# Windowed attention of a transformer layer: two heads per step, scores issued two steps ahead

## The edit

A step now holds both heads of a pair (A and B) for one block of 128 queries, so 128 steps take the place of 256. TensorE's order is given by a list: the scores of steps 0 and 1, and then for each step its transposes, its output matmuls and the scores of two steps later. Scores have a buffer for each head and parity, and the two outputs one buffer each in place of two. The six transposes of a step go to one PSUM tile; VectorE takes all four copies out of it, the two of 16 partitions as well, which ScalarE had copied. ScalarE evicts both outputs of a step behind its output matmuls, and then comes to the next step's exponentials. The number of matmuls and the data that they work on are the same.

```diff
+            pA_bf = [ea(nc.sbuf_tensor(f"pA_bf{i}", [128, 272], BF16)) for i in range(2)]
+            pB_bf = [ea(nc.sbuf_tensor(f"pB_bf{i}", [128, 272], BF16)) for i in range(2)]
+            pt_sb = [ea(nc.sbuf_tensor(f"pt_sb{i}", [128, 512], BF16)) for i in range(2)]
+            pts_sb = [ea(nc.sbuf_tensor(f"pts_sb{i}", [NS, 256], BF16)) for i in range(2)]
...
+            rcA = [ea(nc.sbuf_tensor(f"rcA{i}", [128, 1], F32)) for i in range(2)]
+            rcB = [ea(nc.sbuf_tensor(f"rcB{i}", [128, 1], F32)) for i in range(2)]
...
+            pairs = [(c, qt) for c in range(16) for qt in range(NT_OWN)]
+            NP3 = len(pairs)
...
+            tseq = []
+            tseq.append(("sc", 0))
+            tseq.append(("sc", 1))
+            for i in range(NP3):
+                tseq.append(("tp", i))
+                tseq.append(("av", i))
+                if i + 2 < NP3:
+                    tseq.append(("sc", i + 2))
...
+            def p3_emit_scores(t, i):
+                c, qt = pairs[i]
+                for hh in range(2):
                     h = 2 * c + hh
                     po = hh * 64
                     qsl = q_f[po:po + 64, c, qt * 128:(qt + 1) * 128]
                     ksl = k_f[po:po + 64, c, qt * 128:qt * 128 + 256]
-                    ps = ps_s[i % 2]
-                    if i >= 2:
-                        ctx.wait(t, "SS", ss_ex[i - 2])
-                    t.matmul(ps[:], id_bf[:], masks_bf[:, qt, :], start=True, stop=False)
-                    t.matmul(ps[:, 0:NS], qsl, sinkt_bf[po:po + 64, h * NS:(h + 1) * NS],
+                    ps = (psA if hh == 0 else psB)[i % 2]
+                    t.matmul(ps[:], id_bf[:], masks_bf[:, qt, :],
+                             start=True, stop=False)
+                    t.matmul(ps[:, 0:NS], qsl,
+                             sinkt_bf[po:po + 64, h * NS:(h + 1) * NS],
                              start=False, stop=False)
-                    ctx.inc(t.matmul(ps[:, NS:272], qsl, ksl, start=False, stop=True),
-                            "TS")
-                    ctx.wait(t, "VS", vs_nm[i])
-                    if i >= 2:
-                        ctx.wait(t, "VS", vs_pt[i - 2])
-                        ctx.wait(t, "SS", ss_pt[i - 2])
-                    pb = p_bf[i % 2]
-                    t.transpose(ps_t[i % 2][:, 0:128], pb[:, NS:NS + 128], id_bf[:])
-                    t.transpose(ps_t[i % 2][:, 128:256], pb[:, NS + 128:NS + 256], id_bf[:])
-                    ctx.inc(t.transpose(ps_t2[i % 2][:], pb[:, 0:NS], id_bf[:]), "TS")
-                    ctx.wait(t, "VS", vs_pt[i])
-                    ctx.wait(t, "SS", ss_pt[i])
-                    if i >= 2:
-                        ctx.wait(t, "SS", ss_oe[i - 2])
-                    pav = ps_o[i % 2]
+                    ins = t.matmul(ps[:, NS:272], qsl, ksl, start=False, stop=True)
+                ctx.inc(ins, "TS")
+
+            def p3_emit_tp(t, i):
+                ctx.wait(t, "VS", vs_nm[i])
+                if i >= 2:
+                    ctx.wait(t, "VS", vs_pt[i - 2])
+                pt = ps_tp[i % 2]
+                pa, pb = pA_bf[i % 2], pB_bf[i % 2]
+                t.transpose(pt[:, 0:128], pa[:, NS:NS + 128], id_bf[:])
+                t.transpose(pt[:, 128:256], pa[:, NS + 128:NS + 256], id_bf[:])
+                t.transpose(pt[0:NS, 256:384], pa[:, 0:NS], id_bf[:])
+                t.transpose(pt[:, 384:512], pb[:, NS:NS + 128], id_bf[:])
+                t.transpose(pt[:, 512:640], pb[:, NS + 128:NS + 256], id_bf[:])
+                ins = t.transpose(pt[0:NS, 640:768], pb[:, 0:NS], id_bf[:])
+                ctx.inc(ins, "TS")
+
+            def p3_emit_av(t, i):
+                c, qt = pairs[i]
+                ctx.wait(t, "VS", vs_pt[i])
+                if i >= 1:
+                    ctx.wait(t, "SS", ss_oe[i - 1])
+                for hh in range(2):
+                    h = 2 * c + hh
+                    pav = ps_oA if hh == 0 else ps_oB
+                    co = hh * 256
                     t.matmul(pav[:], v_t[:, qt, h * 64:(h + 1) * 64],
-                             pt_sb[i % 2][:, 0:128], start=True, stop=False)
+                             pt_sb[i % 2][:, co:co + 128], start=True, stop=False)
                     t.matmul(pav[:], v_t[:, qt + 1, h * 64:(h + 1) * 64],
-                             pt_sb[i % 2][:, 128:256], start=False, stop=False)
-                    ctx.inc(t.matmul(pav[:], sinkn_bf[:, h * 64:(h + 1) * 64],
-                                     pts_sb[i % 2][:], start=False, stop=True), "TS")
+                             pt_sb[i % 2][:, co + 128:co + 256], start=False, stop=False)
+                    ins = t.matmul(pav[:], sinkn_bf[:, h * 64:(h + 1) * 64],
+                                   pts_sb[i % 2][:, hh * 128:hh * 128 + 128],
+                                   start=False, stop=True)
+                ctx.inc(ins, "TS")
+
+            def p3_tensor(t):
+                MS.wait_all(t)
+                for kind, i in tseq:
+                    if kind == "sc":
+                        if i >= 2:
+                            ctx.wait(t, "SS", ss_ex[i - 2])
+                        p3_emit_scores(t, i)
+                    elif kind == "tp":
+                        p3_emit_tp(t, i)
+                    else:
+                        p3_emit_av(t, i)
 
             def p3_vector(v):
-                for i, (c, hh, qt) in enumerate(iters):
+                for i in range(NP3):
                     ctx.wait(v, "TS", ts_sc[i])
-                    ctx.inc(v.reduce_max(nmax[i % 2][:], ps_s[i % 2][:], axis=AX,
+                    v.reduce_max(nmA[i % 2][:], psA[i % 2][:], axis=AX, negate=True)
+                    ctx.inc(v.reduce_max(nmB[i % 2][:], psB[i % 2][:], axis=AX,
                                          negate=True), "VS")
                     ctx.wait(v, "SS", ss_ex[i])
-                    v.reciprocal(rcp[i % 2][:], rsum[i % 2][:])
+                    v.reciprocal(rcA[i % 2][:], rsA[i % 2][:])
+                    v.reciprocal(rcB[i % 2][:], rsB[i % 2][:])
                     v.drain()
-                    ctx.inc(v.tensor_scalar_mul(p_bf[i % 2][:], p_bf[i % 2][:],
-                                                rcp[i % 2][:]), "VS")
+                    v.tensor_scalar_mul(pA_bf[i % 2][:], pA_bf[i % 2][:], rcA[i % 2][:])
+                    ctx.inc(v.tensor_scalar_mul(pB_bf[i % 2][:], pB_bf[i % 2][:],
+                                                rcB[i % 2][:]), "VS")
                     ctx.wait(v, "TS", ts_tp[i])
-                    ctx.inc(v.tensor_copy(pt_sb[i % 2][:], ps_t[i % 2][:]), "VS")
+                    v.tensor_copy(pt_sb[i % 2][:, 0:256], ps_tp[i % 2][:, 0:256])
+                    v.tensor_copy(pt_sb[i % 2][:, 256:512], ps_tp[i % 2][:, 384:640])
+                    v.tensor_copy(pts_sb[i % 2][:, 0:128], ps_tp[i % 2][0:NS, 256:384])
+                    ctx.inc(v.tensor_copy(pts_sb[i % 2][:, 128:256],
+                                          ps_tp[i % 2][0:NS, 640:768]), "VS")
 
             def p3_scalar(sc):
-                for i, (c, hh, qt) in enumerate(iters):
+                for i in range(NP3):
+                    c, qt = pairs[i]
                     ctx.wait(sc, "VS", vs_mx[i])
                     if i >= 2:
                         ctx.wait(sc, "TS", ts_tp[i - 2])
-                    ctx.inc(sc.activation(p_bf[i % 2][:], ps_s[i % 2][:], AF.Exp,
-                                          bias=nmax[i % 2][:], scale=1.0,
-                                          accum_out=rsum[i % 2][:]), "SS")
-                    ctx.wait(sc, "TS", ts_tp[i])
-                    ctx.inc(sc.copy(pts_sb[i % 2][:], ps_t2[i % 2][:]), "SS")
+                    sc.activation(pA_bf[i % 2][:], psA[i % 2][:], AF.Exp,
+                                  bias=nmA[i % 2][:], scale=1.0,
+                                  accum_out=rsA[i % 2][:])
+                    ctx.inc(sc.activation(pB_bf[i % 2][:], psB[i % 2][:], AF.Exp,
+                                          bias=nmB[i % 2][:], scale=1.0,
+                                          accum_out=rsB[i % 2][:]), "SS")
                     ctx.wait(sc, "TS", ts_av[i])
-                    if hh == 0 and qt == 0 and c >= 2:
+                    if qt == 0 and c >= 2:
                         OS.wait(sc, ostok[c - 2])
-                    ctx.inc(sc.activation(o_buf[c % 2][hh * 64:hh * 64 + 64,
-                                                       qt * 128:(qt + 1) * 128],
-                                          ps_o[i % 2][:], AF.Copy), "SS")
+                    sc.activation(o_buf[c % 2][0:64, qt * 128:(qt + 1) * 128],
+                                  ps_oA[:], AF.Copy)
+                    ctx.inc(sc.activation(o_buf[c % 2][64:128, qt * 128:(qt + 1) * 128],
+                                          ps_oB[:], AF.Copy), "SS")
 
             def p3_sync(s):
                 for c in range(16):
-                    last_i = c * 16 + 15
```

(62 more changed lines are left out.)

## The program it belongs to

```python
xn = _layernorm(x, axis=-1)
...
q, k = (_rope(q), _rope(k))
...
s_band = jnp.einsum('bhnqd,bhnkd->bhnqk', Qb, Kband) * scale
s_band = jnp.where(mask, s_band, -jnp.inf)
s_sink = jnp.einsum('bhnqd,hsd->bhnqs', Qb, sinks) * scale
p = jax.nn.softmax(jnp.concatenate([s_sink, s_band], axis=-1), axis=-1)
O = jnp.einsum('bhnqs,hsd->bhnqd', p[..., :S], sinks) + jnp.einsum('bhnqk,bhnkd->bhnqd', p[..., S:], Vband)
...
s = y @ Wo.T + bo
...
g = _silu(_L0_ffn_ref(xn, L0_ffn_w_gate_up, L0_ffn_w_down))
x = x + s * g
```

## The kernel as it stood

| | before |
|---|---|
| device time, median of 2 | 3586.4 us (3583.79 to 3589.02) |
| profiled execution: its own time | 3602.81 us |
| profiled execution: span of the slowest core (core 5) | 3601.3 us |
| TensorE matmul, busy share of the span | 69% |
| VectorE / ScalarE, busy share of the span | 23% / 17% |
| granted TensorE clock, mean of the span, cores | 0.788 to 0.791 |

### Profiler output for the unedited kernel

One profiled execution on the slowest core, in us unless ns is written; L12 is line 12 of the kernel. 1 busy time (PEld: TensorE's weight loads), 2 busy tenths in 40 slices (PEclk: granted clock), 3 DMA queues, 4 the chain that ended last, 5 costly groups with the idle time before them and its releaser, 6 DMA issues.

```text
span 3601.3 us, 35063 instructions; the slowest of 8 cores (3544.2 to 3601.3 us)
## 1 busy us (share of the span) xinstructions
PE 2476.1 (69%) x11816; PEld 1126.5 (31%) x11816; DVE 831.6 (23%) x2033; ACT 617.7 (17%) x1618; POOL 136.8 (4%) x259
## 2 busy tenths in 40 slices
PE   2477669833333333333333899999999999999797
PEld 1133226611111111111111344444444444444343
DVE  4343330022222222222222021212120212020224
ACT  3343332122222222222222100000000000000010
POOL 0000000000000000000000000000001010101000
PEclk9998889955555555555555899999999999999896
DMA  2332232300000000000000453535344453535245
GB/s 95 66 53 41 35 53 36 44 3 3 3 4 3 3 4 6 3 3 3 4 3 3 73 94 55 86 59 82 65 77 74 67 85 57 95 57 101 88 72 174
DMA packets 50761, 174.19 MB, mean 48 GB/s; under 512 B 9872, under 2 KB 11040, under 8 KB 46368
## 3 DMA queue, kind: packets, MB, share of 16 engines
q0 software_dynamic: 41616, 135.04, 22.8%
q1 hardware_dynamic: 8976, 36.91, 3.0%
HBM read 294.36 MB, written 12.58 MB: 85 GB/s over the span
## 4 chain that ended last, share of the span: by engine, by line
PE 55%; DVE 14%; issue 10%; ACT 9%; DMA 9%; DVEq 1%; POOL 1%; ACTq 0%; SPq 0%; POOLq 0%
PE ps_d L725 13%; PE ps_g L699 9%; PE ps_u L711 9%; DMA wd_ib<-wd_pack 6%; ACT p_bf L574 4%; PE ps_v L424 4%; DVE nmax L559 3%; PE ps_qk L355 3%; PE ps_s L863 3%; PE ps_s L531 2%; DVE p_bf L564 2%; DVE pt_sb L567 2%; PE ps_o L549 2%; PE ps_t L541 2%; PE ps_o L553 2%
## 5 line engine op out<-in xcount | busy, mean ns | idle before, releaser
L725 PE MATMUL ps_d<-h_ib,wd_ib 128*128 128x512 bf16 x2048 | 459.2, 388 | 45.3 <-DMA wd_ib<-wd_pack 45.3
L541 PE MATMUL ps_t<-id_bf,p_bf 128*128 128x128 bf16 x256 | 67.8, 265 | 590.0 <-DVE p_bf L564 590.0
L699 PE MATMUL ps_g<-xn_f,gbuf 128*128 128x512 bf16 x2048 | 464.2, 380 | 10.0 <-DMA gbuf<-wgu_pack 10.0
L711 PE MATMUL ps_u<-xn_f,ubuf 128*128 128x512 bf16 x2048 | 462.9, 379 | 0.0
L355 PE MATMUL ps_qk<-xn_f,wbuf 128*128 128x512 bf16 (+1 forms) x1280 | 284.8, 381 | 122.1 <-DVE k_f L393 75.0
L725 PEld LDWEIGHTS ps_d<-h_ib,wd_ib 128*128 128x128 bf16 x2048 | 203.6, 100 | 300.8 <-issue 70.1
L740 ACT ACTIVATE tg<-ps_g 128x512 f32<-128x512 f32 x128 | 76.5, 598 | 1244.9 <-PE ps_g L699 1244.9
L699 PEld LDWEIGHTS ps_g<-xn_f,gbuf 128*128 128x128 bf16 x2048 | 200.6, 98 | 252.7 <-issue 12.0
L711 PEld LDWEIGHTS ps_u<-xn_f,ubuf 128*128 128x128 bf16 x2048 | 200.4, 98 | 241.6
L750 DVE TENSOR_TENSOR h_ib<-tg,ps_u 128x512 bf16<-128x512 f32 x128 | 88.0, 688 | 809.9 <-PE ps_u L711 809.9
L559 DVE TENSOR_REDUCE nmax<-ps_s 128x1 f32<-128x272 f32 x256 | 113.1, 442 | 618.3 <-PE ps_s L534 618.3
(11 more groups left out here) (78 smaller groups left out, 1937.9 us busy)
## 6 DMA issues: line engine op xcount, KB each, us to landing
gbuf<-wgu_pack POOLq DMA_DIRECT2D x64, 512.0 KB, 5.9
ubuf<-wgu_pack POOLq DMA_DIRECT2D x64, 512.0 KB, 5.9
wd_ib<-wd_pack POOLq DMA_DIRECT2D x64, 512.0 KB, 18.7
u_buf<-u_ext SPq DMA_DIRECT2D x17, 1024.0 KB, 7.6
wbuf<-wqkv_pack POOLq DMA_DIRECT2D x32, 512.0 KB, 5.2
vbuf<-v_pack POOLq DMA_DIRECT2D x8, 1024.0 KB, 8.3
wobuf<-wo_pack POOLq DMA_DIRECT2D x16, 512.0 KB, 6.0
out<-out_buf SPq DMA_DIRECT2D x8, 1024.0 KB, 5.8
```

The source lines that it names most:

```text
L541: t.transpose(ps_t[i % 2][:, 0:128], pb[:, NS:NS + 128], id_bf[:])
L699: ins = t.matmul(pg[:], gbuf[ic % 2][:, kc * 128:(kc + 1) * 128], xn_f[:, kc, HALO + tsx * 512:HALO + (tsx + 1) * 512], start=(kc == 0), s ...
L711: ins = t.matmul(pu[:], ubuf[ic % 2][:, kc * 128:(kc + 1) * 128], xn_f[:, kc, HALO + tsx * 512:HALO + (tsx + 1) * 512], start=(kc == 0), s ...
L725: ins = t.matmul(pd[:], wd_ib[:, ic, oc * 128:(oc + 1) * 128], h_ib[:, ic, tsx * 512:(tsx + 1) * 512], start=(ic == 0), stop=(ic == 7))
```

## Timing with the edit

The kernel now needs 12.8% less time.

The changed kernel takes 3131.15 us (median), the kernel before 3590.29 us in the same comparison: ratio 0.8718, 95% interval 0.8707 to 0.873, so 12.8% faster. In some executions the cores of one die or of both showed a lower granted clock and took longer: the ratios and the experiments' medians leave these out, and for the two medians above that would make a difference of under 4 us. The profiled execution of the changed kernel spans 3130.4 us on its slowest core (core 1).

The account below looks back on a forecast made before the run. The prediction took the attention's chain through every engine, not TensorE, as the bound: 256 tiles cost about 1270 us. A pair's terms sum to 7.2 us against 9.9; 128 times 2.7 gives 346 us, hence 3240 us, range 3120 to 3300.

Parts of the forecast that it names:

- the pair's chain: In the attention, one step of two heads from the copies' end: 7.2 us against 9.9 for two tiles.
- four copies: Copies after the pair's six transposes: 1.03 us, two at 0.29 and the narrow ones estimated at 0.22.
- exponentials, hand-over, reciprocals: In a pair's step: two exponentials 1.18 us, reciprocals 0.5 (0.33 for one with its hand-over, a second below 0.2).
- two scalings: The pair's two scalings, after the reciprocals and before the hand-over to the transposes: 0.58 us.
- scalings to transposes: Hand-over after the pair's two scalings to its six transposes: 0.36 us.
- output matmuls with hand-over: Six output matmuls of a pair 1.36 us: 0.79 for three with the hand-over to ScalarE, 0.57 for three more.
- transposes with hand-over: Six transposes of a pair, between the scalings' hand-over and the copies: 1.25 us (0.68 and 0.57).
- The rest: Hand-over to TensorE after the copies, 0.36 us, and two output evictions on ScalarE before the next exponentials, 0.54 us.
- a second group of three matmuls: Three more output matmuls on TensorE in a pair's step, after the first three: 0.57 us.
- the branch that did not come: Denser TensorE work lifts the clock from 0.50 to 1.0, saving another 100 to 130 us, near 3120; chance one in four.
- The strongest way to no gain: In-order queues make scores and maxima wait for the previous pair: 9.8 us a pair, time near 3575; within 2% 0.04.

## Review

### Why the prediction was right, and where it was off

**The main cause.** The attention was a chain that passed from engine to engine with little beside it, 4.96 us for each of 256 head tiles. The change shortens it in two ways of like size, which were measured apart. Scores issued two steps ahead, with one head to a step as before, gave 3314.67 us (7.8% less; a step of 3.90 us in place of 4.96). Two heads to a step, with the scores still directly behind the output matmuls, gave 3356.47 us (6.4% less; 8.11 us in place of 9.92 for two heads). Both together gave 3131.15 us (12.8% less; 6.38 us). The parts' sum, 14.2%, is a little more than the whole: issuing the scores ahead takes 2 x 1.06 = 2.12 us from a pair when every head has a step of its own, but only 1.73 when two heads share one. That the shared hand-overs are the reason is read from the timelines.

**Direction and mechanism: right.** The prediction said that scores and row maxima would leave the chain, that 128 chains of two heads would take the place of 256, and that both output evictions would then stand before the next exponentials. All three are shown. With each step's two mask matmuls issued twice, which lengthens the scores by 0.46 us a step, the time stayed (3133.02 us), so scores cost nothing where they now stand. With the next exponentials put before the evictions the step fell from 6.38 to 5.00 us and the kernel to 2962.43 us, so the chain did pass through output matmuls and evictions.

**The size: some 110 us too small a gain.** 3240 us was forecast, with a range of 3120 to 3300, and 3131 measured. The mis-sized term is the sum of the pair's chain, 7.2 us where 6.38 was measured; 0.8 x 128 is 102 us. It counted the second wide copy, the second exponential and the second scaling of a pair at a full recorded duration, and its estimates for a narrow copy (0.22 us) and the second reciprocal (below 0.2) lay above the distance between starts (0.13 and 0.08). In the timeline after, with the prediction's term first and the measured one behind it:

| term | forecast us | measured us |
|---|---|---|
| four copies | 1.03 | 0.74 (1206.66 to 1207.40) |
| exponentials, hand-over, reciprocals | 1.68 | 1.45 (1203.25 to 1204.70) |
| two scalings | 0.58 | 0.48 (1204.70 to 1205.18) |
| scalings to transposes | 0.36 | 0.26 (1205.18 to 1205.44) |
| output matmuls with hand-over | 1.36 | 1.32 (1201.35 to 1202.67) |
| transposes with hand-over | 1.25 | 1.22 (1205.44 to 1206.66) |

The rest (the hand-over behind the copies, and the evictions), forecast at 0.90 us, took 0.83 to 0.92: the hand-over was 0.34 us before this step's output matmuls and 0.25 before the next step's. The first three rows make 0.62 of the 0.79 us in the table. On VectorE, and with ScalarE's exponentials, an instruction that follows another of the same engine with no wait started before the first one's recorded end, so the second of two copies of 0.29 us costs about 0.2. ScalarE's two evictions did not overlap (starts 0.28 us apart, 0.27 recorded), and there the full duration was the right price. For TensorE the prediction had priced a second group of three matmuls by the distance between starts (0.57 us), and both of its rows came within 0.04 us. The price of one more instruction in a row is the distance between starts, and a recorded duration can be more than that. No row of the kernel before showed two like instructions in a row on VectorE or ScalarE in this stage.

The Trainium skill states such an overlap for ScalarE, on the page "ScalarE: Activation LUTs", section "What ACT_TABLE_LOAD costs": back-to-back activations overlap by about 93 ns. The trace agrees for the exponentials, where the second starts at 1203.73 and the first one's accumulator read ends at 1203.82, and does not for the two evictions. For VectorE, the Trainium skill's page "VectorE: DVE Perf Modes" has, in the section "The DRAIN you can't avoid", that the next operation starts only when the pipe is empty, and that one that is not held starts earlier. Here it is the second: the wide copies start 0.21 us apart, with 0.29 us recorded for the first.

**The clock: the branch that did not come.** The prediction gave one chance in four that denser work would lift TensorE's clock, and put the time at 3120 us then. The time came near 3120, but not for that reason: the granted clock stayed at 0.50 (1.2 GHz) in every window read inside the stage, in the changed kernel and in all four experiments, even in the one whose step fell to 5.00 us. The time alone would have seemed to confirm a rise that the clock's rows deny. The range's lower end, 3120 us, was this branch's time; that 3131.15 us lies inside the range, 11 us above that end, is in part luck.

**The strongest way to no gain** was that the scores would not be hidden behind the evictions and exponentials, 9.8 us a pair. The run with two heads to a step and the scores only one step ahead is the nearest to it: 8.11 us, since even then the evictions run beside the score matmuls and cost nothing, and the pair's overlaps remain.

**What stays open.** Why pairing pays was read from timelines, not measured alone. In the run with one head to a step and the scores issued two steps ahead, the gaps between engines along the chain add up to about 1.1 us a step (0.36 from VectorE to TensorE twice, about 0.1 at four more places); the changed kernel has 0.9 to 1.0 in a step of two heads. That is about 1.2 of the 1.4 us by which 2 x 3.90 exceeds 6.38. Whether the move of the two narrow copies from ScalarE to VectorE cost or gave anything wasn't tried. By the timelines they now lie on the chain, for 0.25 us a step (from the wide copies' end at 1207.15 to 1207.40), where ScalarE's narrow copy had run beside VectorE's wide one (1201.07 to 1201.33 beside 1201.08 to 1201.37 in the kernel before). To give them back to ScalarE would take more than a swap of engines: wide and narrow transposes now lie in one PSUM tile, and the Trainium skill's page "PSUM — Partial Sum Buffer", section "PSUM bank collisions raise a hardware error", says that two engines may not access the same bank and partitions at the same time. No run here shows that.

### What to carry to other kernels

Where every engine is mostly idle and the chain of waits passes through all of them, price a step as the sum of one chain, and look for work in it that does not need the step before: issuing the scores two steps ahead was worth 7.8% alone, by the order of the issue on TensorE. Batch two independent items into each step, and price the second by the distance between starts. Then look at what an in-order engine does just before the chain's next link: putting two evictions behind the next exponentials, with no other change, took another 169 us.

### What the runs showed of the hardware that was not expected

- Neighbours on VectorE overlap: wide copies of 0.29 us start 0.21 us apart, narrow ones of 0.20 us 0.13 to 0.14 apart (1207.06, 1207.20, and the maximum at 1207.33). ScalarE's evictions of 0.27 us start 0.28 apart and do not.
- A mask matmul of 272 columns issued twice with the same weights, which were loaded again, added 0.46 us for two, at clock 0.50: its second start came 0.20 us after the first, while the next matmul with other weights comes 0.34 us after a mask matmul (1202.85 behind 1202.51).
- The granted clock stayed at 0.50 (1.2 GHz) with TensorE's matmul records covering 438 of 590 us (the run with exponentials first), as it had with 421 of 1100 before.
